# Separate semaphores for the first loads, and one group's feed-forward a tile later in the order

## The chip, the core and the metric

One core of one Trainium2 chip runs the whole program. The metric is the device time of one execution in microseconds (us), lower is better. A run of the kernel before is the median of three executions; one more execution is recorded by the hardware profiler, and that one has the rows shown below.

## What is computed

The input x is 2 x 1024 tokens of 128 channels, float32. A first block adds to x the normalised output of a small attention in which the 16 heads of one token attend to each other. Then six layers of windowed attention (16 heads of 64, windows of 32 tokens that look one window back) and a gated feed-forward run, and their normalised result is added to x.

```python
x = x + layernorm(head_attention(layernorm(x), Wqkv, Wproj, bproj))
h = layernorm(x)
for i in range(6):
    h = attn_layer(shift_tokens(h), Wqkv[i], q_scale[i], k_scale[i], Wo[i]) + h
    h = ffn_layer(shift_tokens(h), ln_g[i], ln_b[i], W1[i], b1[i], W2[i], b2[i]) + h
out = x + layernorm(h)

def ffn_layer(x, g, b, W1, b1, W2, b2):
    xn = (x - mean(x)) / sqrt(var(x) + 1e-5) * g + b
    a, gate = split(xn @ W1 + b1)
    return a * gelu(gate) @ W2 + b2
```

## The kernel before, in words

The program has three parts, one behind the other, each with one instruction stream per engine: TensorE (PE), VectorE (DVE), ScalarE (ACT), GpSimd (POOL) and SyncE (SP). Activations are kept transposed in SBUF, channels on the 128 partitions. 2048 tokens are 16 tiles of 128 tokens, and four tiles make a group of 512 tokens.

`first_attention` (lines 84 to 461) first issues its loads. SP issues x in four quarters (L159, `xin`), then the projection weight `wp_in` (L160) and bias `bp` (L161), the rope table, and the weights of the first two layers. ACT issues the identity matrix `ident` (L235), the weight `win` (L236) and a mask (L237). The four quarters of x count on one semaphore, `x_loaded` (64 when all are in), and `wp_in`, `bp`, `ident`, `win` and the mask on another, `w_loaded` (80 when all are in). PE waits for 80, transposes `win` (L417) and `wp_in` (L419), then waits for 64 and transposes the first group of x (L425). ACT copies the transposed weights out (`wT` L274, `wpT` L277) and then the group of x (L280). The first layer norm of group 0 follows: mean on PE (L407), centring on DVE (L318), square on ACT (L246), variance on PE (L413), logarithm and exponential on ACT (L251, L253), the product on POOL (L186), and the first projection on PE (L396). The other three groups of x are transposed and copied in between. Before its first centring DVE makes two bf16 copies of identity and mask (L368, L369).

`layers` (from line 570) runs 6 x 16 = 96 tiles and 6 x 4 = 24 groups in an order that a table sets. Step i of the order takes, for each kind of work in the tuple `STEP`, the tile or group whose turn it is: `LATE` says how many steps after its first tile a kind comes. The kinds of a tile are the projections `q`, `k`, `v`, the transposes `qT`, `kT`, the scores `S` (L973, L981), the transposed probabilities `PT` (L989) and the output `O` (L999). The kinds of a group are the output projection `W` (L1007, in two halves `W` and `W1`), `mean` (L1011), `var` (L1014), the three chunks `h0`, `h1`, `h2` of the first feed-forward product (L1018, L1019), and `y`, the second one (L1023). Each PE unit writes one of four PSUM slots, which `assign_slots` hands out in the order of the list; another engine empties the slot. The other engines walk the same steps with the same two functions, `tile_at` and `group_at`. ACT empties `PT` into `pT` and `O` into `oT_grp` (both L715), and runs the three GELUs of a group (L788), which need another activation table than the exponentials: one ACT_TABLE_LOAD stands ahead of them (L788) and one behind (L794). DVE adds the output projection to the stream (L868) and copies it, shifted, to `xsF` (L466, L467), centres (L877), scales (L882, L885), multiplies by the gate (L892) and adds the feed-forward (L898).

In what follows tile 95 is the last tile, group 23 the last group (tiles 92 to 95) and group 22 the last but one. "PT of tile 95" is the PE unit; `mean` of group 23 is the first PE unit of the last layer norm.

`finish` (from line 1029) normalises the four groups of the last layer, adds them to x, transposes back and stores. It starts when all engines have left `layers`.

```python
LATE = {"q": 0, "k": 0, "v": 1, "qT": 1, "kT": 1, "S": 1, "PT": 3, "O": 3, "W": 7, "mean": 8, "var": 8, "h0": 9, "h1": 9, "h2": 9, "y": 10, "W1": 7}
STEP = ("q", "PT", "k", "qT", "W", "O", "W1", "kT", "mean", "y", "v", "var", "h0", "h1", "h2", "S")
```

## Time and profile before

| what | us |
|---|---|
| three executions | 1807.38, 1810.22, 1822.75 |
| their median | 1810.22 |
| the profiled execution's own time | 1820.82 |
| the span of its trace | 1819.0 |
| mean granted clock of TensorE in it | 0.97 |

The profiled execution took 10.6 us more than the median of the three and lies within their spread; its own time is 1.8 us above its span. Times in rows count from the span's start. In a row of the timeline stand the start, the length, the engine, the line of the kernel, the operation, output and inputs, and in brackets how long the engine sat idle before it and what ended that.
### The profile page before, as it was taken

The page shows a single profiled execution, that of the slowest core. Times are in us where ns is not written, and L with a number is a line of the kernel's source. Part 1 is how long each engine was busy: PE and PEld are TensorE (multiplying, and loading weights), DVE is VectorE, ACT ScalarE, POOL GpSimd, SP SyncE. Part 2 cuts the span into 40 slices and gives each one's busy share as a digit, 9 for nine tenths or more (in the row PEclk, how much of TensorE's full clock was granted, in tenths as well). Part 3 has the DMA queues.
Part 4 walks back from the last instruction along what each step waited for, and adds up shares of the span by engine and source line. Part 5 has one row for each costly group of instructions (what it writes and reads, how often), then busy time and mean ns, then how long its engine had stood idle before and what let it go on. Part 6 is the DMA issues. An engine that isn't in the chain of part 4 may idle for free. (4 is left out here: it accounts for less than half of the span.)

```text
span 1819.0 us, 67475 instructions
## 1 busy us (share of the span) xinstructions
PE 1689.6 (93%) x30124; PEld 1048.6 (58%) x30124; DVE 1381.8 (76%) x1486; ACT 1038.0 (57%) x1357; POOL 1135.6 (62%) x578
## 2 busy tenths in 40 slices
PE   6775899999999998999999999999999999999986
PEld 4552465656665665566656565666656666665652
DVE  3872898887887878678878778788877887877832
ACT  2222565566566566566557556656756665765543
POOL 4772887666666666567666667666675665666611
PEclk9995899999999999999999999999999999999989
DMA  5000121122222113222213221213221222221210
GB/s 150 1 1 0 36 73 49 43 54 57 83 66 55 47 45 91 60 55 55 55 40 92 65 64 52 58 37 91 66 63 40 55 55 55 66 66 37 54 37 23
DMA packets 75892, 99.55 MB, mean 55 GB/s; under 512 B 22486, under 2 KB 35540, under 8 KB 75476
## 3 DMA queue, kind: packets, MB, share of 16 engines
q1 hardware_dynamic: 74916, 94.91, 19.1%
q8 instruction: 238, 3.90, 0.9%
q14 instruction: 50, 0.41, 0.1%
q10 hardware_dynamic: 688, 0.33, 0.1%
HBM read 18.64 MB, written 1.05 MB: 11 GB/s over the span
## 5 line engine op out<-in xcount | busy, mean ns | idle before, releaser
L679 POOL TENSOR_TENSOR rot<-rot 128x1024 f32<-128x1024 f32 x192 | 454.1, 2371 | 265.8 <-DVE rot L834 265.7
L685 POOL TENSOR_TENSOR rot<-rot,rsqrt 128x1024 f32<-128x1024 f32 x192 | 363.8, 1916 | 263.2 <-ACT rsqrt L730 263.2
L952 PE MATMUL ring<-w_qkv,xsA 128*128 128x512 f32 x768 | 374.1, 611 | 4.5 <-PEq L154 4.5
L721 ACT ACTIVATE squares<-ring 128x1024 f32<-128x1024 f32 x192 | 197.2, 1028 | 223.1 <-PE ring L952 222.9
L831 DVE TENSOR_TENSOR rot<-ring,rope_layer 128x1024 f32<-128x1024 f32 x192 | 234.8, 1223 | 67.5 <-ACT squares L721 54.9
L834 DVE TENSOR_TENSOR rot<-ring,rope_layer 128x1024 f32<-128x1024 f32 x192 | 233.3, 1215 | 0.0
L966 PEld LDWEIGHTS ring<-ident,rot 128*128 128x128 f32 x1536 | 177.2, 143 | 82.9 <-issue 67.4
L966 PE MATMUL ring<-ident,rot 128*128 128x128 f32 x1536 | 207.9, 279 | 15.4 <-DVE l_prob L854 7.9
L999 PEld LDWEIGHTS ring<-pT,v_win 64*64 64x64 f32 x9216 | 194.8, 138 | 47.1 <-issue 47.1
L842 DVE TENSOR_REDUCE ss<-squares 128x16 f32<-128x1024 f32 x192 | 220.4, 1190 | 0.2 <-issue 0.2
L999 PE MATMUL ring<-pT,v_win 64*64 64x32 f32 x9216 | 207.0, 223 | 14.6 <-issue 14.6
L715 ACT ACTIVATE oT_grp<-ring 128x1024 f32<-128x1024 f32 x96 | 98.5, 1026 | 188.2 <-PE ring L1007 161.8
L952 PEld LDWEIGHTS ring<-w_qkv,xsA 128*128 128x128 f32 x768 | 132.1, 191 | 110.1 <-issue 101.5
L999 PE MATMUL ring<-pT,v_tok 64*64 64x32 f32 x3072 | 193.5, 222 | 2.0 <-issue 1.9
L690 POOL TENSOR_TENSOR l_prob<-l_prob,rsum 128x1024 f32<-128x1024 f32 x96 | 182.8, 1905 | 12.8 <-DVE rsum L863 12.8
L849 DVE TENSOR_REDUCE nmax_l<-ring 128x16 f32<-128x1024 f32 x96 | 117.2, 1221 | 86.4 <-PE ring L981 86.3
L960 PE MATMUL ring<-w_qkv,xsA 128*128 128x512 f32 x384 | 182.1, 597 | 0.3 <-ACT qT L715 0.3
L1007 PE MATMUL ring<-oT_grp,w_o 128*128 128x512 f32 x384 | 174.9, 599 | 0.0
L999 PEld LDWEIGHTS ring<-pT,v_tok 64*64 64x64 f32 x3072 | 164.8, 139 | 1.3 <-issue 1.3
L981 PE MATMUL ring<-kT,qT 64*32 64x64 f32 x12288 | 148.2, 224 | 15.1 <-issue 15.1
L981 PEld LDWEIGHTS ring<-kT,qT 64*32 64x32 f32 x12288 | 143.6, 105 | 23.2 <-issue 17.0
L715 ACT ACTIVATE v_tok<-ring 128x1024 f32<-128x1024 f32 x96 | 98.0, 1021 | 91.3 <-PE ring L960 91.3
(122 smaller groups left out, 2422.3 us busy)
## 6 DMA issues: line engine op xcount, KB each, us to landing
v_win<-v_tok SPq DMA_DIRECT2D x384, 128.0 KB
v_win<-v_tok SPq DMA_DIRECT2D x384, 64.0 KB
w_qkv<-in_L_ffn_Wqkv SPq DMA_DIRECT2D x18, 512.0 KB, 6.4
w_o<-in_L_ffn_Wo SPq DMA_DIRECT2D x24, 128.0 KB, 3.4
w<-in_L_ffn_W SPq DMA_DIRECT2D x6, 341.0 KB
xin<-in_L_attn_x SPq DMA_DIRECT2D x4, 256.0 KB, 4.6
rope<-in_rope SPq DMA_DIRECT2D x1, 1024.0 KB, 6.6
out<-e_rows SPq DMA_DIRECT2D x4, 256.0 KB, 2.3
```

The source lines that it names most:

```text
L679: nc.gpsimd.tensor_tensor(rot[:, x, n % 2, :], rot[:, x, n % 2, :], rot2[:, x, :], ALU.add).then_inc(rot_ready[x], 1)
L685: nc.gpsimd.tensor_tensor(hv, hv, yv[:, x * HEADS:(x + 1) * HEADS, None].broadcast_to([P, HEADS, DH]), ALU.mult).then_inc(unit_ready[x], 1)
L690: nc.gpsimd.tensor_tensor(prob[:, n % 2], prob[:, n % 2], rs[:, n % 2, :, :, None].broadcast_to([P, NC, 2, 2 * WIN]), ALU.mult).then_inc(p ...
L715: nc.scalar.activation(out, unit(kind, n) if in_ is None else in_, ACT.Copy).then_inc(drained[slot(kind, n)], 1)
L721: nc.scalar.activation(sqr[:, x, :], unit("qk"[x], n), ACT.Square).then_inc(sq_ready[x], 1)
L831: nc.vector.tensor_tensor(heads(rot[:, x, n % 2, :]), heads(unit(kind, n)), table(0), ALU.mult).then_inc(t1_ready[x], 1)
L834: nc.vector.tensor_tensor(heads(rot2[:, x, :]), heads(unit(kind, n))[:, :, ::-1, :], table(1), ALU.mult).then_inc(drained[slot(kind, n)], 1)
L842: nc.vector.tensor_reduce(ss[:, x * HEADS:(x + 1) * HEADS], sqr[:, x, :].rearrange("p (h d) -> p h d", h=HEADS), AX.X, ALU.add).then_inc(s ...
L952: m = nc.tensor.matmul(ps[:, h * GT:(h + 1) * GT], c.xsA[:, tile_col(n):tile_col(n) + P], wt.qkv[:, layer % 2, f:f + GT], start=True, stop ...
L966: m = nc.tensor.transpose(ps[:, ch * P:(ch + 1) * P], rot[:, x, n % 2, ch * P:(ch + 1) * P], c.ident[:])
L981: m = nc.tensor.matmul(ps[32 * j:32 * j + 32, r * GT + ch * 64:r * GT + ch * 64 + 64], qT[64 * r:64 * r + 64, ch, 32 * j:32 * j + 32], kT[ ...
L999: m = nc.tensor.matmul(ps[64 * a:64 * a + 64, col:col + 32], window(n, j, r)[:, ch + a, :], pT[64 * r:64 * r + 64, ch + a, 32 * j:32 * j + ...
```

## The change

Two things are changed. In `first_attention` each quarter of x, the identity and `win` get a semaphore of their own; `w_loaded` counts what is left (`wp_in`, `bp` and the mask, 48). PE transposes group 0 of x first, then `win`, then goes on to the first layer norm; `wp_in` is transposed behind the last group of x. ACT copies in the same new order, and DVE centres group 0 ahead of its two bf16 copies. In `layers`, `group_at` puts `h0`, `h1`, `h2` and `y` of group 22 one step later, on every engine that asks it.

```diff
-        x_loaded, w_loaded, const_loaded = sem("x_loaded"), sem("w_loaded"), sem("p_const_loaded")
+        x_loaded = [sem(f"x_loaded{g}") for g in range(4)]
+        ident_loaded, win_loaded, w_loaded, const_loaded = (sem(n) for n in ("ident_loaded", "win_loaded", "w_loaded", "p_const_loaded"))
...
-                    sp.dma_start(xin[:, 4 * h:4 * h + 4, :], x_rows[:, 4 * h:4 * h + 4, :]).then_inc(x_loaded, 16)
+                    sp.dma_start(xin[:, 4 * h:4 * h + 4, :], x_rows[:, 4 * h:4 * h + 4, :]).then_inc(x_loaded[h], 16)
...
-                act.dma_start(c.ident[:], c.ident_dram).then_inc(w_loaded, 16)
-                act.dma_start(win[:], wqkv.rearrange("(a p) m -> p a m", p=P)).then_inc(w_loaded, 16)
+                act.dma_start(c.ident[:], c.ident_dram).then_inc(ident_loaded, 16)
+                act.dma_start(win[:], wqkv.rearrange("(a p) m -> p a m", p=P)).then_inc(win_loaded, 16)
...
-                act.wait_ge(wT_filled, 1)
-                nc.scalar.activation(wT[:].rearrange("p (c d h) -> p c d h", c=3, d=D1),
-                                     score_ps[:, 0, 0:QKV].rearrange("p (h c d) -> p c d h", h=H1, c=3), ACT.Copy).then_inc(wT_ready, 1)
-                act.wait_ge(wT_filled, 2)
-                nc.scalar.activation(wpT[:], score_ps[:, 1, 0:P], ACT.Copy).then_inc(wT_ready, 1)
                 for g in range(NG):
                     act.wait_ge(filled["xT"], g + 1)
                     nc.scalar.activation(c.x0[:, cols(g)], unit("xT", g), ACT.Copy).then_inc(drained[slot("xT", g)], 1)
                     if g == 0:
+                        act.wait_ge(wT_filled, 1)
+                        nc.scalar.activation(wT[:].rearrange("p (c d h) -> p c d h", c=3, d=D1),
+                                             score_ps[:, 0, 0:QKV].rearrange("p (h c d) -> p c d h", h=H1, c=3), ACT.Copy).then_inc(wT_ready, 1)
                         act.wait_ge(cleared, 3)
                         square(0, 0)
                         deviation(0, 0)
+                act.wait_ge(wT_filled, 2)
+                nc.scalar.activation(wpT[:], score_ps[:, 1, 0:P], ACT.Copy).then_inc(wT_ready, 1)
...
-                dve.wait_ge(w_loaded, 80)
+                centre(0, 0)
+                dve.wait_ge(ident_loaded, 16)
+                dve.wait_ge(w_loaded, 48)
                 nc.vector.tensor_copy(c.identb[:], c.ident[:]).then_inc(cast_ready, 1)
                 nc.vector.tensor_copy(c.mask[:], c.mask32[:]).then_inc(cast_ready, 1)
-                centre(0, 0)
...
-                pe.wait_ge(w_loaded, 80)
-                for j in range(3):
-                    m = nc.tensor.transpose(score_ps[:, 0, j * P:(j + 1) * P], win[:, j, :], c.ident[:])
-                m.then_inc(wT_filled, 1)
-                nc.tensor.transpose(score_ps[:, 1, 0:P], wp_in[:], c.ident[:]).then_inc(wT_filled, 1)
-                pe.wait_ge(cleared, 3)
+                pe.wait_ge(ident_loaded, 16)
                 for g in range(NG):
-                    pe.wait_ge(x_loaded, 64)
+                    pe.wait_ge(x_loaded[g], 16)
...
                     if g == 0:
+                        pe.wait_ge(win_loaded, 16)
+                        for j in range(3):
+                            m = nc.tensor.transpose(score_ps[:, 0, j * P:(j + 1) * P], win[:, j, :], c.ident[:])
+                        m.then_inc(wT_filled, 1)
+                        pe.wait_ge(cleared, 3)
                         mean(0, 0)
                         variance(0, 0)
+                pe.wait_ge(w_loaded, 48)
+                nc.tensor.transpose(score_ps[:, 1, 0:P], wp_in[:], c.ident[:]).then_inc(wT_filled, 1)
                 pe.wait_ge(wT_ready, 2)
...
+PUT_OFF = ("h0", "h1", "h2", "y")
+
+
 def group_at(i, kind):
     g, r = divmod(i - LATE[kind], TPG)
+    if kind in PUT_OFF and g == GROUPS - 2:
+        r -= 1
     return g if r == 0 and 0 <= g < GROUPS else None
```

TensorE at the start of `first_attention`, the kernel before (`score_ps` and `side_ps` are PSUM; what stands in brackets are the semaphores that the row waits for):

```order
L417 MATMUL score_ps<-ident,win 128x128 [waits w_loaded]
L417 MATMUL score_ps<-ident,win 128x128 x2
L419 MATMUL score_ps<-ident,wp_in 128x128
L425 MATMUL side_ps<-ident,xin 128x128 [waits x_loaded,p_cleared]
L425 MATMUL side_ps<-ident,xin 128x128 x3
L407 MATMUL side_ps<-x,ones_d 128x512 [waits side0_drained]
```

and the changed kernel:

```order
L422 MATMUL side_ps<-ident,xin 128x128 [waits x_loaded0,ident_loaded]
L422 MATMUL side_ps<-ident,xin 128x128 x3
L427 MATMUL score_ps<-ident,win 128x128 [waits win_loaded]
L427 MATMUL score_ps<-ident,win 128x128 x2
L409 MATMUL side_ps<-x,ones_d 128x512 [waits side0_drained,p_cleared]
L415 MATMUL side_ps<-sd,ones_d 128x512 [waits p_sq_ready]
L422 MATMUL side_ps<-ident,xin 128x128 [waits side0_drained,x_loaded1]
```

The transposes of group 0 of x stand ahead of those of `win` and wait for two loads instead of nine; the transpose of `wp_in` has gone from here to the place behind the fourth group of x.

ACT behind its first table load, up to the first evacuations of the projection, the kernel before:

```order
L274 ACTIVATE wT<-score_ps 128x384 [waits wT_filled]
L277 ACTIVATE wpT<-score_ps 128x128 [waits wT_filled]
L280 ACTIVATE x<-side_ps 128x512 [waits p_xT_filled]
L246 ACTIVATE sd<-xc 128x512 [waits side1_drained,p_cleared]
L251 ACTIVATE sd<-side_ps,eps 128x512 [waits p_var0_filled]
L253 ACTIVATE sd<-sd 128x512 [waits p_log_ready]
L280 ACTIVATE x<-side_ps 128x512 [waits p_xT_filled] x3
L295 ACTIVATE qkv<-qkv_ps 128x384 [waits qkv_filled] x2
```

and the changed kernel:

```order
L276 ACTIVATE x<-side_ps 128x512 [waits p_xT_filled]
L279 ACTIVATE wT<-score_ps 128x384 [waits wT_filled]
L247 ACTIVATE sd<-xc 128x512 [waits side1_drained,p_cleared]
L252 ACTIVATE sd<-side_ps,eps 128x512 [waits p_var0_filled]
L254 ACTIVATE sd<-sd 128x512 [waits p_log_ready]
L276 ACTIVATE x<-side_ps 128x512 [waits p_xT_filled] x3
L285 ACTIVATE wpT<-score_ps 128x128 [waits wT_filled]
L296 ACTIVATE qkv<-qkv_ps 128x384 [waits qkv_filled] x2
```

The copy of `wpT` now stands between the copies of the last three groups of x and the first `qkv`.

ACT near the end of `layers`, the kernel before. The first row empties O of tile 94; `pT` is PT of tile 95, the second `oT_grp` is O of tile 95, the GELUs are those of group 22, and `f_sd` is the square of group 23:

```order
L715 ACTIVATE oT_grp<-ring 128x8x128 [waits O_filled_l]
L788 ACT_TABLE_LOAD [waits slot3_drained,w_ffn_loaded]
L788 ACTIVATE gelu<-ring,b 128x512 [waits h0_filled_l]
L788 ACTIVATE gelu<-ring,b 128x512 [waits slot1_drained,w_ffn_loaded,h1_filled_l]
L788 ACTIVATE gelu<-ring,b 85x512 [waits slot1_drained,w_ffn_loaded,h2_filled_l]
L794 ACT_TABLE_LOAD
L715 ACTIVATE pT<-ring 128x1024 [waits PT_filled_l,O_filled_l]
L715 ACTIVATE oT_grp<-ring 128x8x128 [waits O_filled_l]
L774 ACTIVATE f_sd<-f_xn 128x512 [waits slot3_drained]
```

and the changed kernel:

```order
L724 ACTIVATE oT_grp<-ring 128x8x128 [waits O_filled_l]
L724 ACTIVATE pT<-ring 128x1024 [waits PT_filled_l,O_filled_l]
L724 ACTIVATE oT_grp<-ring 128x8x128 [waits O_filled_l]
L797 ACT_TABLE_LOAD [waits slot3_drained,w_ffn_loaded]
L797 ACTIVATE gelu<-ring,b 128x512 [waits h0_filled_l]
L797 ACTIVATE gelu<-ring,b 128x512 [waits slot1_drained,w_ffn_loaded,h1_filled_l]
L797 ACTIVATE gelu<-ring,b 85x512 [waits slot2_drained,w_ffn_loaded,h2_filled_l]
L803 ACT_TABLE_LOAD
L783 ACTIVATE f_sd<-f_xn 128x512 [waits slot3_drained]
```

PT and O of tile 95 stand ahead of the GELUs and of both table loads.

TensorE behind O of tile 95, the kernel before: `y` of group 22 (`hidden`), the output projection of group 23 (`oT_grp`), and its mean and variance:

```order
L1023 MATMUL ring<-hidden,w 128x512 [waits slot1_drained,slot0_drained]
L1023 MATMUL ring<-hidden,w 128x512 [waits slot0_drained]
L1023 MATMUL ring<-hidden,w 128x512 [waits slot2_drained]
L1007 MATMUL ring<-oT_grp,w_o 128x512 [waits slot1_drained,slot2_drained]
L1007 MATMUL ring<-oT_grp,w_o 128x512 x7
L1011 MATMUL ring<-xsF,ones_d 128x512 [waits xsF_ready,slot3_drained]
L1014 MATMUL ring<-f_sd,ones_d 128x512 [waits f_sq_ready,slot1_drained]
```

and the changed kernel, with the three chunks of group 22's first product ahead (`f_xn`):

```order
L1027 MATMUL ring<-f_xn,w 128x512 [waits f_xn_ready,slot2_drained]
L1028 MATMUL ring<-f_xn,w 128x512
L1027 MATMUL ring<-f_xn,w 128x512 [waits f_xn_ready,slot3_drained]
L1028 MATMUL ring<-f_xn,w 128x512
L1027 MATMUL ring<-f_xn,w 85x512 [waits f_xn_ready,slot1_drained]
L1028 MATMUL ring<-f_xn,w 85x512
L1016 MATMUL ring<-oT_grp,w_o 128x512 [waits slot0_drained]
L1016 MATMUL ring<-oT_grp,w_o 128x512 x7
L1032 MATMUL ring<-hidden,w 128x512 [waits slot2_drained]
L1032 MATMUL ring<-hidden,w 128x512 [waits slot3_drained]
L1032 MATMUL ring<-hidden,w 128x512 [waits slot1_drained]
L1020 MATMUL ring<-xsF,ones_d 128x512 [waits xsF_ready,slot3_drained]
```

The six rows of `f_xn` stood ahead of PT of tile 95 before; `y` of group 22 now stands behind the output projection of group 23 and ahead of its mean.

## Rows read from the trace of the kernel before

**Rows 1.** The page: busy us of each engine, share of the span, instructions.

```profile
PE 1689.6 (93%) x30124; PEld 1048.6 (58%) x30124; DVE 1381.8 (76%) x1486; ACT 1038.0 (57%) x1357; POOL 1135.6 (62%) x578
```

**Rows 2.** The timeline from 0 to 45 us, all engines: start, length, instruction, idle before.

```profile
0.74 2.10 SPq L159 DMA_DIRECT2D xin<-in_L_attn_x  x4
...
1.19 0.45 ACTq L236 DMA_DIRECT2D win<-in_L_attn_Wqkv  x1
...
3.43 0.43 SPq L161 DMA_DIRECT2D bp<-in_L_attn_bproj  x1
...
8.09 0.90 PE L417 MATMUL score_ps<-ident,win 128*128 128x128 f32 x3 [8.09 <-DMA bp<-in_L_attn_bproj]
...
9.00 1.06 PE L425 MATMUL side_ps<-ident,xin 128*128 128x128 f32 x4
...
9.42 0.27 ACT L277 ACTIVATE wpT<-score_ps 128x128 f32<-128x128 f32 x1
...
10.75 2.08 PE L407 MATMUL side_ps<-x,ones_d 128*128 128x512 f32 x2 [0.69 <-ACT x L280]
...
17.70 1.55 ACT L280 ACTIVATE x<-side_ps 128x512 f32<-128x512 f32 x3
...
19.36 1.53 PE L396 MATMUL qkv_ps<-wT,xn 128*128 128x384 f32 x4 [0.79 <-POOL xn L186]
```

**Rows 3.** DMA issues of the first 1.2 us: KB each, us from issue to landing.

```profile
xin<-in_L_attn_x SPq DMA_DIRECT2D x1, 256.0 KB, 3.2
...
win<-in_L_attn_Wqkv ACTq DMA_DIRECT2D x1, 192.0 KB, 3.8
...
ident<-in_ident ACTq DMA_DIRECT2D x1, 64.0 KB, 2.0
```

**Rows 4.** DMA issues of the first 4 us, same columns.

```profile
bp<-in_L_attn_bproj SPq DMA_DIRECT2D x1, 0.5 KB, 4.6
```

**Rows 5.** The timeline of TensorE, 1747.9 to 1751 us.

```profile
1747.96 1.69 PE L989 MATMUL ring<-ident,l_prob 128*128 128x128 f32 x8
...
1750.87 0.39 PE L999 MATMUL ring<-pT,v_win 64*64 64x32 f32 x5 [1.22 <-issue]
```

**Rows 6.** The timeline of TensorE from 1755 to 1790 us, in pieces.

```profile
1755.67 2.07 PE L1018 MATMUL ring<-f_xn,w 128*128 128x512 f32 x2
...
1762.34 0.93 PE L989 MATMUL ring<-ident,l_prob 128*128 128x128 f32 x7
...
1765.65 0.44 PE L999 MATMUL ring<-pT,v_win 64*64 64x32 f32 x8 [2.28 <-issue]
...
1769.22 4.30 PE L1023 MATMUL ring<-hidden,w 128*128 128x512 f32 x6
...
1773.37 7.03 PE L1007 MATMUL ring<-oT_grp,w_o 128*128 128x512 f32 x16
...
1782.23 1.10 PE L1011 MATMUL ring<-xsF,ones_d 128*128 128x512 f32 x2 [1.84 <-DVE xsF L467]
```

**Rows 7.** The timeline of POOL, ACT and DVE, 1731 us to the end.

```profile
1753.34 1.90 POOL L690 TENSOR_TENSOR l_prob<-l_prob,rsum 128x1024 f32<-128x1024 f32 x1 [9.81 <-DVE rsum L863]
...
1763.24 1.28 ACT L794 ACT_TABLE_LOAD   x1
...
1764.53 1.02 ACT L715 ACTIVATE pT<-ring 128x1024 f32<-128x1024 f32 x1
...
1781.66 0.42 DVE L467 COPY xsF<-xT 64x512 f32<-64x512 f32 x1
```

**Rows 8.** Stretches of 4 us near the end: busy time of each engine, granted clock, DMA.

```profile
1752.00:1756.00 4.00, 2.99 (x97) 2.79 (x93) 1.22 (x2) 0.19 (x1) 1.90 (x1) 0.50 0.19 56
...
1768.00:1772.00 4.00, 4.00 (x55) 2.39 (x49) 0.00 (x0) 1.02 (x1) 0.00 (x0) 0.50 0.01 4
...
1772.00:1776.00 4.00, 4.00 (x11) 1.84 (x10) 0.75 (x1) 0.00 (x0) 0.00 (x0) 0.97 0.00 0
...
1788.00:1792.00 4.00, 3.20 (x5) 1.42 (x6) 0.62 (x2) 0.65 (x1) 0.00 (x0) 0.66 0.00 0
```

## The prediction

> **What bounds the kernel now.** I read the page first: TensorE is busy 93% of the span, the next engine 76% [rows 1]. Between the start and the last tiles TensorE sets the time, and the change touches nothing there, so it can only pay where TensorE stands still for something else. There are two such places, the first 20 us and the last 70 us, and I read the timeline of both.
>
> At the start TensorE does nothing until 8.09 us, and what releases it is the landing of the bias `bp` [rows 2]: issued at 3.43 us, landed 4.6 us later, so at 8.03 us [rows 2, 4]. What the first group of x needs is there much earlier: its quarter of x is issued at 0.74 and lands 3.2 us later, at 3.94; the identity takes 2.0 us; `win`, issued at 1.19, takes 3.8 and is there at 4.99 [rows 2, 3]. The chain that follows is one of single instructions: x transposed from 9.00, mean from 10.75, and so on to the first projection at 19.36 [rows 2].
>
> Near the end, TensorE has run out of projections and each unit waits for ACT or DVE. O of tile 94 ends where h0 of group 22 begins, at 1755.67; PT of tile 95 begins at 1762.34, O of tile 95 at 1765.65, `y` of group 22 at 1769.22, the output projection of group 23 at 1773.37, its mean at 1782.23 [rows 6]. Everything behind the mean (variance, feed-forward of group 23, `finish`) is one chain to the end. So the end of the kernel moves with the start of that mean.
>
> **The start, step by step.** TensorE can begin 0.06 us after the landing at 3.94, as it did after `bp` (8.03 to 8.09), so at 4.00. From the transposes of x to the mean it is 10.75 - 9.00 = 1.75 us [rows 2], the copy on ACT included, which makes 5.75. The transposes of `win` now stand between them. The four of x are issued in 0.85 us (the four transposes ahead take 8.09 to 9.00, with a little for the start), so TensorE is free at 4.85; `win` is in at 4.99, its three transposes take about 0.64 at that pace from 5.05, to 5.7, and with the write behind them I let the mean begin at 5.85. That is 4.9 us earlier than 10.75. ACT copies `wT` while TensorE runs the mean, which lasts 2.08 us [rows 2]: hidden. DVE's two casts, now behind the centring, wait for `bp` at 8.03; in the new timeline that is about when the centring ends, and DVE's next work comes only behind the first projection, some 6 us later: nothing.
>
> One wait is new. The first projection waits for both transposed weights, and the copy of `wpT` now stands on ACT behind the three copies of x, which end at 17.70 + 1.55 = 19.25 in the old timeline; the copy takes 0.27 [rows 2], so the projection would begin at about 19.55 instead of 19.36, 0.2 us later. Queued behind the waiting projection are all of TensorE's tiles, so it counts in full. The transpose of `wp_in` itself is hidden: TensorE issues it while ACT still copies x, and `bp` is long in. Sum of the start: 4.9 - 0.2 = **4.7 us**. Bounds: 5.0 if the transposes of `win` and the new wait hide completely (5.75 instead of 5.85, and no 0.2), 3.8 if `win` lands a microsecond later. A shift here is passed on, since the part behind it waits only for engines; the loads of the layers are issued without a wait and are used after 180 us.
>
> **The end, step by step.** I lay the same pieces in the new order, from 1755.67 where O of tile 94 ends.
>
> PT of tile 95 comes first. Its input is ready at 1755.24, when POOL's last product ends [rows 7]. For PT and the ACT copy until O starts I take the same piece of tile 94, which ran in just this manner: 1747.96 to 1750.87, 2.91 us [rows 5]. In the kernel before this piece took 1765.65 - 1762.34 = 3.31 us, because ACT was still at its GELUs and at the table load of 1763.24, and `pT` began only at 1764.53 [rows 6, 7]. O of tile 95 takes 1769.22 - 1765.65 = 3.57 us. So O ends at 1755.67 + 2.91 + 3.57 = 1762.15. Then h0 to h2 of group 22: 1762.34 - 1755.67 = 6.67 us, to 1768.82. Then the output projection, 16 matmuls in 7.03 us, to 1775.85. Then `y`, 6 matmuls: before they took 1773.37 - 1769.22 = 4.15 us, partly at the lower clock (granted 0.50 from 1768 to 1772 [rows 8]); behind the projection the clock is up, and at 7.03/16 = 0.44 us each they take 2.6 us, to 1778.45.
>
> The mean waits for the DVE copies. Before, the last of them ended at 1782.08 [rows 7], and the mean began at 1782.23, 1.83 us behind the end of the projection (1780.40). In the new order the copies would allow it at 1775.85 + 1.83 = 1777.68, and `y` is late next, by 0.8 us. So the mean begins at 1778.45 instead of 1782.23, **3.8 us** earlier. In words: 0.4 from ACT, 1.55 from `y` at the higher clock, and 1.85 from `y` standing where TensorE stood idle for DVE.
>
> What else moved: the GELUs and both table loads now run beside h and the output projection. ACT has no other work until the square of group 23. DVE's gates follow h2 by one GELU and one product, while the projection on TensorE lasts 7 us, so they are through before DVE's own addition of the projection at 1775.9. DVE's addition of `y` is one pass over 512 columns and falls beside the mean (1.10 us for its two matmuls [rows 6]), just hidden; without that cover the centring would come later by up to its own length.
>
> The load of the table can be weighed against a rule. The row of 1763.24 lasts 1.28 us and the copy behind it begins 0.01 us after its end [rows 7]. The Trainium skill, "ScalarE: Activation LUTs", section "What ACT_TABLE_LOAD costs", gives 1283 ns for the load and about 1380 ns more of draining at every switch. By the page a load taken off the chain would give back some 1.4 us more than I count; by the row there is no such drain here, and the sum stays with the row.
>
> **Sum.** 4.7 + 3.8 = 8.5 us. Against the profiled execution that is 1820.82 - 8.5 = 1812.3; its span is 1.8 us shorter than its time, and this rest is not changed. The median of the runs is 1810.22, so the forecast is 1801.7, or 0.47% faster.
>
> **The unknown: TensorE's clock at the end.** h of group 22 ran its first matmuls at the lower clock (two of them in 2.07 us, where the mean at 1782.23 takes 1.10 for two) and the rest at the higher [rows 6]. The granted clock was 0.50 while O of tile 94 ran, and it was 0.50 in 1768 to 1772 while O of tile 95 ended and `y` began, though TensorE is shown busy all of the time; 0.97 in the next 4 us, with `y` and the projection [rows 8]. Now both O stand close together, and h follows. Low bound of the cost: both O and all of h at the higher clock. O of a tile takes about half, 1.8 us less; h takes 12 x 0.44 = 5.3, 1.4 less; and the low stretch in the feed-forward of group 23 (0.66 in 1788 to 1792 [rows 8]) goes too, some 1.5 us less: 4.7 us in all. High bound: all of h low, 12 x 0.88 = 10.5 us, 3.9 more. I take the row of h as it was, since it also followed an O.
>
> The Trainium skill, "TensorE: Matmul & The Clock Gate", section "What's actually happening", says that the default state is throttled and that recent activity of the array releases it. By that rule a second O behind the first gives no more release than the first did, and h begins cold; the granted 0.50 through both O agrees. It makes the two cases below likelier than their opposite.
>
> **The rivals.**
> 1. The clock comes back only behind h of group 22. For it: 0.50 through both O. Against: h after O of tile 94 recovered in its first third. 3.9 us of the end are lost: 1801.7 + 3.9 = 1805.6.
> 2. Slower than before: the clock stays low from PT of tile 95 through the projection and `y` of group 22. Then h costs 3.9 more, the projection 7.0 more, `y` 2.6 more, 13.5 together; less the 8.5 gained that is 5.0 us slower, 1815.2. It decides against the change once more than 8.5 us are lost, that is when the low stretch reaches beyond the middle of the projection (3.9 + 4.6). Against it: dense 512-column matmuls brought the clock up within 4 us twice in rows 6 and 8.
> 3. The clock is better than before: 4.7 us more, 1797.0. For it: the gap of TensorE between projection and mean is filled now. Against: nothing in the rows shows an O at the higher clock here.
> 4. The change at the start does not do what it says: quarter 0 of x is not used earlier, because its load lands with the others when nine loads share the DMA engines, or a shift of the start is taken back in the first attention. Then only the end pays: 1810.22 - 3.8 = 1806.4. Against it is the landing time of 3.2 us, which the old semaphore only hid.
>
> **How the numbers follow.** Forecast 0.50; rival 1 0.20, rival 2 0.07, rival 3 0.13, rival 4 0.10. The runs of the kernel before lie between 2.8 us below and 12.5 us above their median, so each case has some spread of its own. The range is 1795 to 1811: from rival 3 with 2 us below it, to rivals 1 and 4 with 4 to 5 us above them; rival 2 and some spread are left out. About 1% is what a measurement of this kernel can tell from no change; that is 18.1 us. Every case lies inside it, and only spread between runs, or effects I have not seen, leads outside: faster by over 1% 0.05, within 1% 0.92, slower by over 1% 0.03.
>
> **What would show it.** In the changed profile TensorE's first row is the transposes of x at about 4.0 us, released by x and not by `bp`; the mean follows at 5.8 and the first projection at 14.7, released by ACT's copy of `wpT`. At the end `pT` of tile 95 follows `oT_grp` of tile 94 with no table load between, `y` of group 22 begins where the projection of group 23 ends, and from the end of O of tile 94 to the mean of group 23 it is 22.8 us, where it was 26.6. A first transpose near 8 us would make the first half wrong; a piece of 26 us or more from O to the mean, with half clock in the projection, would make the second half wrong.

## The result, and the profile after

The changed kernel takes 1810.45 us (median of 22 executions, 1802.49 to 1815.89), the kernel before 1817.18 us (22 executions, 1807.38 to 1829.46). The ratio is 0.9958, 95% interval 0.9944 to 0.9972: 7.6 us faster, with 5.1 to 10.2 in the interval (the two medians by themselves are 6.7 us apart). The three executions shown ahead of the prediction had a median of 1810.22, 7 us under what 22 of them give.

The profiled executions differ by more than the medians: spans of 1804.5 and 1819.0 us, 14.5 us apart. The page's row of busy engines answers to [rows 1]:

```profile
PE 1681.8 (93%) x30124; PEld 1044.0 (58%) x30124; DVE 1382.3 (77%) x1486; ACT 1038.0 (58%) x1357; POOL 1136.3 (63%) x578
```

The instructions are the same in number; TensorE is busy for 7.8 us less, and the rest of the 14.5 is idle time that went. The timelines tell where each part was won. The start of the changed kernel, all engines, answers to [rows 2]:

```profile
4.13 1.09 PE L422 MATMUL side_ps<-ident,xin 128*128 128x128 f32 x4 [4.13 <-DMA xin<-in_L_attn_x]
...
5.22 0.90 PE L427 MATMUL score_ps<-ident,win 128*128 128x128 f32 x3
...
6.00 2.05 PE L409 MATMUL side_ps<-x,ones_d 128*128 128x512 f32 x2
...
13.16 1.27 POOL L187 TENSOR_TENSOR xn<-xc,sd 128x512 f32<-128x512 f32 x1 [10.14 <-ACT sd L254]
...
14.50 0.27 ACT L285 ACTIVATE wpT<-score_ps 128x128 f32<-128x128 f32 x1
14.82 1.56 PE L398 MATMUL qkv_ps<-wT,xn 128*128 128x384 f32 x4 [0.74 <-ACT wpT L285]
```

TensorE's first work is now x, released by its own quarter at 4.13 and no longer by `bp` at 8.09, and the first projection begins at 14.82 instead of 19.36: 4.54 us. In the last row the releaser is ACT's copy of `wpT`, not POOL as before: POOL's product was done at 14.43, 0.39 us ahead.

The tail of TensorE answers to [rows 5, 6]:

```profile
1742.42 0.53 PE L1008 MATMUL ring<-pT,v_win 64*64 64x32 f32 x10 [2.12 <-issue]
...
1743.53 1.94 PE L998 MATMUL ring<-ident,l_prob 128*128 128x128 f32 x8 [0.37 <-POOL l_prob L699]
1746.69 0.44 PE L1008 MATMUL ring<-pT,v_win 64*64 64x32 f32 x8 [1.22 <-issue]
...
1751.02 2.07 PE L1027 MATMUL ring<-f_xn,w 128*128 128x512 f32 x2
...
1757.91 7.03 PE L1016 MATMUL ring<-oT_grp,w_o 128*128 128x512 f32 x16
1764.78 2.74 PE L1032 MATMUL ring<-hidden,w 128*128 128x512 f32 x6
1767.36 1.02 PE L1020 MATMUL ring<-xsF,ones_d 128*128 128x512 f32 x2
1769.97 1.10 PE L1023 MATMUL ring<-f_sd,ones_d 128*128 128x512 f32 x2 [1.59 <-ACT f_sd L783]
1773.90 2.05 PE L1027 MATMUL ring<-f_xn,w 128*128 128x512 f32 x2 [2.84 <-DVE f_xn L894]
```

The first row is the end of O of tile 94; then PT and O of tile 95, h of group 22, the projection of group 23, `y` of group 22 and the mean of group 23, the last three without a gap; then its variance and its h. The other engines there answer to [rows 7]:

```profile
1745.56 1.02 ACT L724 ACTIVATE pT<-ring 128x1024 f32<-128x1024 f32 x1 [1.35 <-PE ring L998]
...
1752.17 1.28 ACT L797 ACT_TABLE_LOAD   x1
...
1766.14 0.42 DVE L471 COPY xsF<-xT 64x512 f32<-64x512 f32 x1
1767.56 0.75 DVE L907 SCALAR_TENSOR_TENSOR xT<-ring,b,xT 128x512 f32<-128x512 f32 x1 [0.99 <-PE ring L1032]
1768.47 0.69 DVE L886 TENSOR_TENSOR f_xn<-xsF,ring 128x512 f32<-128x512 f32 x1 [0.17 <-PE ring L1020]
```

No table load stands between `oT_grp` of tile 94 and `pT` of tile 95 any more; DVE's copies for the mean end at 1766.56, and `y` is what holds the mean to 1767.36. Before, the mean followed the copies by 0.15 us, so the lateness is 0.65 us (0.77 forecast). DVE's addition of `y` ends at 1768.31, just ahead of the centring at 1768.47. Stretches of 4 us (columns as in [rows 8]: engines' busy time, granted clock, DMA):

```profile
1748.00:1752.00 4.00, 3.64 (x89) 2.97 (x86) 0.00 (x0) 0.87 (x1) 0.00 (x0) 0.50 0.00 0
1752.00:1756.00 4.00, 4.00 (x8) 1.74 (x7) 0.60 (x1) 2.12 (x3) 0.00 (x0) 0.71 0.02 4
1756.00:1760.00 4.00, 4.00 (x10) 1.60 (x9) 1.65 (x3) 2.56 (x3) 0.00 (x0) 1.00 0.00 0
...
1772.00:1776.00 4.00, 2.10 (x3) 1.09 (x4) 1.24 (x2) 1.73 (x2) 0.00 (x0) 0.50 0.00 0
```

Half clock from PT of tile 95 (the stretch before the first has 0.50 too) to the first third of h, full clock through projection and `y`: the clock of the forecast, not that of rivals 1 to 3.

**Two fixed points for every run.** Executions of one kernel differ by 9 to 22 us where ten or more were timed, and the profiled ones differ most in the long part in the middle. So I cut each profiled execution at the first projection and at DVE's addition of group 22's projection, which stands ahead of everything that the second half of the change moves. The experiments' kernels are included; they come below.

| kernel | first projection | from there to the addition | addition to mean of 23 | addition to the end |
|---|---|---|---|---|
| before | 19.36 | 1711.3 | 51.6 | 88.3 |
| after | 14.82 | 1704.2 | 48.3 | 85.4 |
| after, once more | 13.41 | 1704.6 | 49.2 | 86.8 |
| start only | 15.15 | 1710.7 | 50.0 | 89.2 |
| end only | 19.20 | 1703.9 | 49.2 | 86.7 |
| semaphores only | 18.84 | 1709.0 | 49.7 | 88.8 |
| `y` later | 13.74 | 1704.7 | 48.6 | 86.1 |
| `wpT` early | 15.04 | 1702.5 | 47.7 | 84.4 |
| gaps of group 23 filled | 15.20 | 1718.5 | 47.8 | 87.2 |
| gaps of O filled | 15.72 | 1708.5 | 46.4 | 83.1 |
| fillers and `wpT` early | 13.73 | 1700.7 | 46.6 | 84.1 |
| pad of three, twice | 13.98, 14.08 | 1716.6, 1713.5 | 48.4, 48.3 | 85.8, 85.5 |
| thirty matmuls more | 13.92 | 1740.2 | 46.1 | 82.8 |

The 14.5 us of the two profiled executions are 4.5 at the start, 7.1 in the middle and 2.9 at the end. The change touches nothing in the middle, and the profiled execution of before lies 3.6 us above its kernel's median (1820.82 against 1817.18), that of after 4.1 us below (1806.35 against 1810.45): 7.7 us, about this middle. The column of the middle does fall into two sets: 1709.0 to 1711.3 with the old end, 1702.5 to 1704.7 in the five executions of after, end only, `y` later and `wpT` early. The rest doesn't bear that out. Gaps of group 23 filled has the code of after up to the addition and 1718.5 there. End only has 1703.9, and 7 us of middle with 3 of end would be a ratio near 0.9945, where it was timed at 0.9998 (below); its profiled execution was 1.8 us under its median, that of start only 5.7 over. What makes the middle up is shown further down.

### The profile page after: what moved, and what is told of

The parts are those of the page before. It is cut to its first block and busy times, and to the rows that moved or that the text cites. A ratio compares the mean times of both kernels' runs of the same rounds, so it can differ in the third digit from the quotient of the medians.

```text
span 1804.5 us, 67476 instructions
## 1 busy us (share of the span) xinstructions
PE 1681.8 (93%) x30124; PEld 1044.0 (58%) x30124; DVE 1382.3 (77%) x1486; ACT 1038.0 (58%) x1357; POOL 1136.3 (63%) x578
## 5 line engine op out<-in xcount | busy, mean ns | idle before, releaser
L975 PEld LDWEIGHTS ring<-ident,rot 128*128 128x128 f32 x1536 | 177.2, 143 | 83.1 <-issue 68.4
L1008 PE MATMUL ring<-pT,v_win 64*64 64x32 f32 x9216 | 205.3, 222 | 13.4 <-issue 13.3
L858 DVE TENSOR_REDUCE nmax_l<-ring 128x16 f32<-128x1024 f32 x96 | 117.3, 1222 | 86.8 <-PE ring L990 86.8
L990 PEld LDWEIGHTS ring<-kT,qT 64*32 64x32 f32 x12288 | 143.7, 105 | 22.9 <-issue 16.4
```

The source lines that it names most:

```text
L975: m = nc.tensor.transpose(ps[:, ch * P:(ch + 1) * P], rot[:, x, n % 2, ch * P:(ch + 1) * P], c.ident[:])
L990: m = nc.tensor.matmul(ps[32 * j:32 * j + 32, r * GT + ch * 64:r * GT + ch * 64 + 64], qT[64 * r:64 * r + 64, ch, 32 * j:32 * j + 32], kT[ ...
L1008: m = nc.tensor.matmul(ps[64 * a:64 * a + 64, col:col + 32], window(n, j, r)[:, ch + a, :], pT[64 * r:64 * r + 64, ch + a, 32 * j:32 * j + ...
```

## The experiments

**The two halves apart.** Start only takes the second half of the change out, end only is the kernel before with that half alone. Their edits against after and before:

```diff
-    if kind in PUT_OFF and g == GROUPS - 2:
-        r -= 1
```

```diff
+    if kind in PUT_OFF and g == GROUPS - 2:
+        r -= 1
```

> The change at the start alone, group 22 in its old place. If the two halves add up and the rest of the difference between the two profiles (7.1 us between the first projection and the last layer) is spread between executions, the first projection begins at 14.8 us, from DVE's addition of the projection of group 22 to the end of the span it is 88.3 us as before, and the time is about 4.5 us below the kernel before (ratio 0.9975, with an interval of 0.003 each way). If the earlier start speeds the middle as well, the stretch from the first projection to that addition is near the 1704.2 us of the changed kernel's profile, not the 1711.3 us of the kernel before, and the ratio is about 0.994.

> Group 22's feed-forward one tile later alone, the start as before. Theory of two halves: first projection at 19.4 us, from DVE's addition of the projection of group 22 to the end 85.4 us as in the changed kernel (88.3 before), ratio about 0.9984. Rival: the end gains only because the clock happened to lie well in the one profile; then this stretch is 87 to 89 us here.

Measured: start only 1811.07 us (12 executions), ratio to the kernel before 0.9976 (0.9959 to 0.9993), or 4.4 us. End only 1813.42 us (12), ratio 0.9998 (0.9977 to 1.0019). The start shows by itself. The end doesn't: its interval reaches from a gain of 4.2 us to a loss of 3.5, so it neither shows nor excludes 3 us. What shows the end is the table: with the old order the stretch from the addition to the end is 88.3, 89.2 and 88.8 us (mean 88.8), with the new one and nothing else changed in the tail 85.4, 86.7, 84.4, 86.8, 85.8 and 85.5 (mean 85.8). No old one is below any new one: 3.0 us. Of these 1.9 are won ahead of the mean of group 23 (50.4 against 48.5 in the same kernels) and 1.1 behind it: in start only and semaphores only the variance of group 23 ran at the lower clock (4.8 and 4.7 us to the next unit, 3.9 in before and after).

**The new wait, and `y` three steps later.** `wpT` early moves the second weight's transpose and copy back ahead of the first mean, so that the projection waits for POOL alone. `y` later puts `y` of group 22 behind the variance of group 23, so that the mean isn't late for it.

```diff
-                act.wait_ge(wT_filled, 2)
-                nc.scalar.activation(wpT[:], score_ps[:, 1, 0:P], ACT.Copy).then_inc(wT_ready, 1)
+                        act.wait_ge(wT_filled, 2)
+                        nc.scalar.activation(wpT[:], score_ps[:, 1, 0:P], ACT.Copy).then_inc(wT_ready, 1)
...
-                pe.wait_ge(w_loaded, 48)
-                nc.tensor.transpose(score_ps[:, 1, 0:P], wp_in[:], c.ident[:]).then_inc(wT_filled, 1)
+                        pe.wait_ge(w_loaded, 48)
+                        nc.tensor.transpose(score_ps[:, 1, 0:P], wp_in[:], c.ident[:]).then_inc(wT_filled, 1)
```

```diff
-        r -= 1
+        r -= 3 if kind == "y" else 1
```

> As the changed kernel, but wp_in is transposed right behind the variance of group 0, and ACT copies it right behind its deviation, ahead of the copies of the other groups of x. If the wait of the first projection for that copy costs what the trace shows (0.25 us: POOL's product ends at 14.43, the projection starts at 14.82 behind ACT's copy, and 0.14 us of it is the usual hand-over), the projection starts at 14.6 us, released by POOL. Rival: ACT's copy ahead of the three x copies makes those late, and the transposes of x with them; the projection does not wait for them, so it would show only in the second group's norm. The total moves by less than runs can tell.

> As the changed kernel, but y of group 22 three steps later instead of one, so that it stands behind the variance of group 23, where TensorE sat idle 2.8 us for DVE. If y on the path (0.8 us ahead of the mean) and the fall of the clock in that idle gap are what is left, the mean comes 1.8 us behind the projection instead of 2.6, the feed-forward of group 23 runs wholly at the higher clock (its first four matmuls in 1.9 us instead of 3.6), and the stretch from the addition of group 22's projection to the end is 85.4 - 0.8 - 1.7 = 82.9 us. Rival: y takes the gap but h0 of group 23 then waits for it, and the clock falls in the gap between mean and variance instead: 84.6 us or more.

Measured: `wpT` early 1808.01 us (12), ratio 0.9962 (0.9940 to 0.9985); `y` later 1810.19 (12), ratio 0.9971 (0.9952 to 0.9990). Neither is told apart from after. With `wpT` early POOL does release the projection, 0.15 us behind its product instead of 0.39:

```profile
13.62 1.27 POOL L187 TENSOR_TENSOR xn<-xc,sd 128x512 f32<-128x512 f32 x1 [10.61 <-ACT sd L254]
...
15.04 1.21 PE L398 MATMUL qkv_ps<-wT,xn 128*128 128x384 f32 x3 [0.29 <-POOL xn L187]
```

Against the 0.39 of after the wait costs 0.24 us, as predicted. But the product itself came 0.46 us later, and the projection is at 15.04. `y` later was a miss:

```profile
1767.05 1.10 PE L1020 MATMUL ring<-xsF,ones_d 128*128 128x512 f32 x2 [1.77 <-DVE xsF L471]
1769.68 2.05 PE L1023 MATMUL ring<-f_sd,ones_d 128*128 128x512 f32 x2 [1.53 <-ACT f_sd L783]
1771.52 3.26 PE L1032 MATMUL ring<-hidden,w 128*128 128x512 f32 x6
1774.62 1.04 PE L1027 MATMUL ring<-f_xn,w 128*128 128x512 f32 x2
```

The mean waits for DVE alone, but the clock falls behind the two gaps of 1.77 and 1.53 us that now stand close together: the variance takes 2.05 us where after has 1.10, `y` 3.1 to the next unit instead of 2.6, and h of group 23 starts 1.3 us later behind the addition (56.2 against 54.8). h itself then takes 5.2 us at full clock instead of 7.4, so the end lies at 86.1 us, between the 85.4 and 86.8 of the two executions of after. As cover in front of the mean `y` is worth about what its lateness costs.

**Semaphores alone.** The loads keep their own semaphores, but TensorE and ACT take their old order, and the end is as before. TensorE's added lines; ACT's copies go back in the same way.

```diff
+                pe.wait_ge(win_loaded, 16)
+                for j in range(3):
+                    m = nc.tensor.transpose(score_ps[:, 0, j * P:(j + 1) * P], win[:, j, :], c.ident[:])
+                m.then_inc(wT_filled, 1)
+                pe.wait_ge(w_loaded, 48)
+                nc.tensor.transpose(score_ps[:, 1, 0:P], wp_in[:], c.ident[:]).then_inc(wT_filled, 1)
+                pe.wait_ge(cleared, 3)
                 for g in range(NG):
...
```

> Own semaphores for the quarters of x, the identity and win, but all instructions in the order of the kernel before (win, wp_in, then x), and group 22 in its old place. If the order is what pays and the semaphores only allow it, TensorE transposes win at about 5.2 us, stands at wp_in until its semaphore (with the bias on it) is full at 8.1, and the first x is transposed at 8.2 instead of 9.0: the first projection at 18.5, a gain of 0.8 of the 4.5 us. Rival: the semaphores alone give the gain, first projection near 15.

Measured: 1818.41 us in one execution.

```profile
5.29 0.88 PE L420 MATMUL score_ps<-ident,win 128*128 128x128 f32 x3 [5.29 <-DMA win<-in_L_attn_Wqkv]
8.22 0.48 PE L423 MATMUL score_ps<-ident,wp_in 128*128 128x128 f32 x1 [2.05 <-DMA bp<-in_L_attn_bproj]
8.49 1.06 PE L429 MATMUL side_ps<-ident,xin 128*128 128x128 f32 x4
18.84 1.62 PE L398 MATMUL qkv_ps<-wT,xn 128*128 128x384 f32 x4 [0.33 <-POOL xn L187]
```

The transposes of `win` go early, then TensorE stands in front of `wp_in` until `bp` is in, with x queued behind it, and 0.5 us is left of the gain. So the semaphores alone don't pay. That the order alone wouldn't either is argued and not run: the transposes of x need the identity, which counted on one semaphore with `bp`.

**What keeps the clock low in the tail.** Two explanations for half clock through PT and O of tile 95: the small matmuls of O don't count as activity, or TensorE's gaps between the units bring it down. Gaps of O filled puts 512-column matmuls with an unused result into the slot that is written next, where TensorE would stand still; gaps of group 23 filled does so behind the mean and the variance.

```diff
                     ps = ring[:, s, :]
+                    for _ in range({("PT", 94): 3, ("O", 94): 3, ("PT", 95): 1, ("O", 95): 3}.get((kind, n), 0)):
+                        nc.tensor.matmul(ps[:, 0:GT], c.ones_d[:], c.x0[:, 0:GT], start=True, stop=True)
```

```diff
+                    for _ in range({("var", 23): 3, ("h0", 23): 6}.get((kind, n), 0)):
```

> As the changed kernel, with matmuls of no use (512 columns) in the idle gaps around the last two O: 3 ahead of PT of tile 94, 3 ahead of O of tile 94, 1 ahead of PT of tile 95, 3 ahead of O of tile 95. If it is the idle gaps that keep the clock down, both O take about 2 us instead of 4.3, and h of group 22 5.3 us instead of 6.9: the end is 4 to 6 us shorter. If the small matmuls of O themselves do not hold the clock up, O stays near 3.6 us each and the end changes by less than 1 us either way.

> As the changed kernel, with matmuls of no use in the slots that are about to be written: 3 of 512 columns ahead of the variance of group 23 and 6 ahead of its h0, where TensorE stands idle 1.6 and 2.8 us. If idleness in these gaps makes the clock fall, h0 to h2 of group 23 then run at 0.43 us a matmul from the start and the stretch from the addition of group 22's projection to the end is 1.5 to 1.9 us shorter, 83.5 to 83.9 us. If the low clock there has another cause, the stretch stays at 85.4 us.

Measured: gaps of O filled 1809.11 us (5), ratio 0.9947 (0.9930 to 0.9965). Timeline of TensorE and its stretches:

```profile
1750.30 1.10 PE L1000 MATMUL ring<-ident,l_prob 128*128 128x128 f32 x8
1751.23 2.74 PE L954 MATMUL ring<-x,ones_d 128*128 128x512 f32 x6
1753.90 0.32 PE L1010 MATMUL ring<-pT,v_win 64*64 64x32 f32 x8
...
1755.90 1.13 PE L1029 MATMUL ring<-f_xn,w 128*128 128x512 f32 x2
```

```profile
1748.25:1752.25 4.00, 3.99 (x81) 2.64 (x74) 0.01 (x1) 1.78 (x2) 1.90 (x1) 1.00 0.02 4
1752.25:1756.25 4.00, 4.00 (x134) 2.67 (x133) 0.00 (x0) 0.48 (x2) 0.00 (x0) 1.00 0.01 4
```

O of tile 95 takes 1753.90 to 1755.90, 2.0 us, where it takes 4.3 in after, at a granted clock of 1.00; h follows at full clock in 5.3 us instead of 6.9. So O does keep the clock up when nothing stands still around it (O of tile 93, between dense units, takes 2.0 us at 1.00 in every profile, before included). The explanation by small matmuls falls, that by gaps stands. But the 2.3 us that O gained aren't all clock. O of tile 95 in after has a stop of its own behind the 101st of its 128 matmuls, of the kind that the next run is about:

```profile
1750.03 0.32 PE L1008 MATMUL ring<-pT,v_win 64*64 64x32 f32 x2 [0.36 <-issue]
```

In before the same unit took 3.57 us, at half clock too (0.50 from 1765.38 on) but without a stop. So the clock is worth 1.6 us (3.57 to 2.0) and the stop 0.76, and the fillers took away both. The prediction's third rival put the price of the full clock at 4.7 us; here the mean comes 1.9 us earlier and the end 2.4 us, because the fillers are a little longer than the gaps: O of tile 95 starts 3.6 us behind its PT instead of 3.2.

Gaps of group 23 filled was my miss: 1812.15 us (10), ratio 0.9971 (0.9955 to 0.9988). One float32 matmul of 512 columns is two rows in the trace, so six fillers are

```profile
1785.81 5.31 PE L954 MATMUL ring<-x,ones_d 128*128 128x512 f32 x12
1790.95 1.02 PE L1029 MATMUL ring<-f_xn,w 128*128 128x512 f32 x2
```

5.1 us in a gap of 2.8. h of group 23 ran at full clock, 1.02 us a pair instead of 2.05, and yet started 2.4 us later behind the addition than in after; the end of that kernel is 1.8 us later.

**Thirty small matmuls ahead of the layers.** In both kernels TensorE stops inside rows of small matmuls with "issue" as the releaser, that is, waiting for nothing that the profile shows. Waits of TensorE of the changed kernel from 200 to 1700 us (us in total, times, longest); the kernel before has 13.4 and 12.0 in these two:

```profile
PE ring L990 <- issue: 13.2, 10, 2.1
PE ring L1008 <- issue: 11.9, 16, 2.8
```

I counted TensorE's records from its first: these stops, in all kernels, stand at the same place modulo 256 (193 to 195), whatever instruction is there. The page has a row of the queue that brings instructions:

```profile
q8 instruction: 238, 3.90, 0.9%
```

238 packets of 16.4 KB for 61109 records of TensorE, one per 257: the stops lie where a new block of instructions begins. The Trainium skill, "Runtime: NRT & Kernel Launch", section "Instruction fetch mechanics", gives blocks of 256 instructions and calls the crossing of a boundary mostly hidden; here the place agrees, and 25 us in 1500 are not hidden. To see whether it is place or program that stops TensorE I shifted the stream by 120 instructions (a float32 matmul is two passes, each a weight load and a matmul).

```diff
+                for _ in range(30):
+                    nc.tensor.matmul(ring[:, 3, 0:GT // 8], c.ones_d[:], c.x0[:, 0:GT // 8], start=True, stop=True)
                 for kind, n in ORDER:
```

> As the changed kernel, with 30 small matmuls (64 columns, into a slot that is written over later) ahead of the first unit of the layers; nothing else moves and no output changes. It is for the stops of TensorE in the middle of a row of small matmuls that no wait in the program explains: 1.5 us behind the 120th of the 128 score matmuls of tile 95, and 2.1 us behind the 111th matmul of O of tile 94. If they come from fetching TensorE's instructions, they sit at fixed places in the stream, and come 30 matmuls earlier, behind about the 90th and the 81st. If they come from data or a semaphore, they stay where they are.

Measured: 1838.83 us in one execution, 20.7 us over the median of before beside it (1818.13). 13.0 us are the added matmuls themselves. The stops grew too (the same view; 41.1 us in these rows, 25.1 in after):

```profile
PE ring L992 <- issue: 23.4, 16, 2.0
PE ring L1010 <- issue: 12.6, 20, 1.4
...
PE ring L963 <- issue: 5.1, 3, 1.9
```

The place modulo 256 stayed, and with it the stops went to other instructions. Where I looked for them I was wrong: 120 instructions are 60 rows of matmuls and not 30, and S of tile 95 and O of tiles 94 and 95 had no stop at all.

That makes this run a second look at the tail, with no filler in it:

```profile
1777.77 1.73 PE L1000 MATMUL ring<-ident,l_prob 128*128 128x128 f32 x7 [3.91 <-POOL l_prob L699]
...
1784.50 2.07 PE L1029 MATMUL ring<-f_xn,w 128*128 128x512 f32 x2
```

O of tile 95 runs from 1780.93 to 1784.50, at half clock, and takes 3.57 us as in before. The mean comes 46.1 us behind the addition and the end 82.8, as early as with the fillers (46.4 and 83.1), here because the stops are gone from the last tiles and h takes 6.3 us. With 13 us of other costs the run was too coarse to price the stops, so a smaller shift followed.

**Three small matmuls, the kernel unaltered, and both small gains together.** Pad of three is the edit above with `range(3)`, on the changed kernel: 12 instructions. Fillers and `wpT` early joins two edits shown above.

> The changed kernel with three small matmuls (64 columns, result unused) ahead of the first unit of the layers, which is 12 instructions of TensorE more in front of all tiles; the arithmetic of the tail is unaltered. Theory (TensorE stops at every 256th instruction of its stream, wherever that falls): the stop inside O of tile 94 comes 6 matmuls earlier in its row (after 105 of 128 instead of 111), the one in S of tile 95 after 115 of 128 instead of 121 counted with their two passes, sum of such stops unaltered at 29 us within 3, span as the changed kernel's within its spread of 6 us. Rival (the stops belong to something in the program, a wait or a data path): they stay at 111 and 121.

> The changed kernel unaltered, timed beside the two below on one chip. Expected as measured before: ratio to the kernel before 0.996 (0.994 to 0.998). The theory (its middle part differs from execution to execution, start and end do not): first projection at 14.8 us within 0.2, and from DVE's addition of group 22's projection to the mean of group 23 about 48.3 us within 0.5; the middle anywhere from 1702 to 1711 us. The rival (this change made the middle faster by 7 us): middle at 1704 within 1 again.

> Both small gains in one kernel: the weight's second transpose early, and dense matmuls with an unused result ahead of PT and O of tiles 94 and 95. Theory of the clock (gaps of TensorE bring it down in the tail): both O at the higher clock in 2.1 us each, from the addition to the mean of group 23 46.3 us (48.3 unaltered) and 83.0 to the span's end, ratio to the kernel before 0.9945, that is some 2 us below the changed kernel of this call. Rival (what one execution showed of the tail was chance): O in 4.4 us again, no difference from the changed kernel beside it.

> The kernel of the run before once more, timed: its profiled execution took 1818.2 us, where the changed kernel's took 1806.6 in that call. Theory (12 more instructions ahead of all tiles move TensorE's stops to worse places: 36.7 us of them instead of 26.7 to 29.2): some 8 to 10 us of the gain are gone, ratio to the kernel before 1.001 (0.998 to 1.003). Rival (one slow execution; the change's gain does not depend on where the instructions lie): ratio 0.996 to 0.997 as for the changed kernel.

Pad of three, the stops in the tail; the rows of after stand below it:

```profile
1746.84 0.34 PE L992 MATMUL ring<-kT,qT 64*32 64x64 f32 x14 [0.94 <-issue]
```

```profile
1735.91 0.32 PE L990 MATMUL ring<-kT,qT 64*32 64x64 f32 x8 [1.52 <-issue]
```

In the scores of tile 95, 8 matmuls of 128 are left behind the stop in after and 14 with the pad: six fewer done, as 12 instructions of which half are matmuls must give. In O of tile 94 the stop moved from behind 111 matmuls to behind 105. So the place in the stream decides, not the program. The sum I had wrong: I expected it unaltered at 29 us, and it grew, because new stops came into the projections (L963) and transposes (L977), which had next to none (window 200 to 1700):

```profile
PE ring L992 <- issue: 13.0, 11, 1.9
PE ring L1010 <- issue: 12.2, 14, 2.9
PE ring L963 <- issue: 7.4, 8, 1.6
...
PE ring L977 <- issue: 4.2, 7, 0.8
```

36.8 us in these four rows against 25.1 in after. The single execution took 1818.20 us. Timed, the pad gives 1817.47 us (12), ratio to the kernel before 1.0019 (1.0000 to 1.0038), where after has 0.9958 and, once more beside the pad's first run, 0.9961 (0.9945 to 0.9978; 1808.77 us, 12). The added matmuls take 1.5 us, and 1.0019 - 0.9960 of 1815 is 10.7 us (some 6 to 15 with the two intervals): twelve instructions ahead of the layers undo as much as the change gains. Its own two stretches stay won (first projection 13.98 and 14.08, end 85.8 and 85.5). Before with the same pad was not run, so how the two kernels compare at another place of the boundaries is not shown. The stops of 190 to 1790 us, all together, are 29.2 and 26.7 us in the two profiles of after and 36.7 and 33.0 in the two with the pad, 7 us more in the mean.

Why three matmuls do this I can give as a reckoning from the trace, not as a run: in after every stop of over 0.3 us ends 8.9 us or more behind the beginning of the instruction 512 places earlier, and no two blocks in a row pass in under 8.3. If two blocks take at least about 9 us to bring (an estimate from these rows), a stop comes where two blocks are used up faster, and that hangs on how the boundaries cut the dense stretches. Laying the boundaries of after elsewhere by this rule gives more stops for 12 and for 120 instructions than for none, and puts the place that before and after share among the better ones. The tail shows the same from another side: O of tile 94 lasts 5.05 us in six executions at a mean granted clock of 0.53 to 0.99, with a stop of 0.70 to 2.39 us in it. What a faster clock gives there, the stop takes back.

**What the middle is made of.** With the stops in view the middle can be taken apart. For the 13 profiled executions other than that with thirty matmuls more I took the time from the first unit of the layers to the addition, the time that the granted clock was at 0.50 before it (from 190 us on) and the sum of TensorE's stops (190 to 1790 us). Five of them:

| execution | layers to the addition | clock at 0.50 | stops |
|---|---|---|---|
| before | 1547.9 | 30.7 | 28.3 |
| after | 1545.4 | 23.9 | 29.2 |
| after, once more | 1541.8 | 17.1 | 26.7 |
| fillers and `wpT` early | 1537.8 | 13.7 | 24.5 |
| gaps of group 23 filled | 1556.8 | 37.5 | 34.2 |

All 13 follow 1506 + 0.41 x low clock + 1.07 x stops with no rest over 3.0 us (correlation 0.96). With only the stops that lie ahead of the addition the factors are about 0.45 and 1.2, with no rest over 1.6 us. It is a fit and not an experiment: stops cost about their own length, a microsecond at half clock some 0.4, and both differ from one execution to the next in kernels whose code is the same there.

The kernel unaltered was partly a miss for me: its first projection was at 13.41 us (14.8 within 0.2 expected) and its mean 49.2 us behind the addition (48.3 within 0.5), and the middle was 1704.6, which was the sign of the rival. What speaks against that rival is the timing of end only, and the 1718.5 of gaps of group 23 filled.

Fillers and `wpT` early: 1807.35 us (9), ratio 0.9954 (0.9929 to 0.9979), against 0.9961 of after beside it. O took 2.0 us again and the mean came 46.6 us behind the addition (46.3 expected), so what the fillers do in the tail was no chance (that it is clock and stops together, not clock alone, stands above); the end came 84.1 us behind it, 1 us worse than expected. As a version that beats after by 2 us it isn't shown: the intervals are wider than that.

## Why the prediction was right or wrong

Both mechanisms were right, and the change gained 7.6 us where 8.5 were forecast. Three steps failed: the time that the sum starts from (1810.22, measured 1817.18), the term for O of tile 95 (3.57 us, measured 4.33), and the sentence that about 1% is what can be told from no change, with the 0.92 put on it (22 executions of each resolved 0.14%).

- **The start, 4.7 us forecast.** Right. 4.54 in the profiled executions; over all that have the changed order of the start without `wpT` early, the first projection lies between 13.41 and 15.72, mean 14.5, against 19.36 and 19.20: 4.8. Start only is 4.4 us faster by its timing. The single steps: x at 4.13 (4.00), `win` at 5.22 (5.05), mean at 6.00 (5.85), the new wait 0.24 (0.2), `wpT` as the releaser as said. What I had not seen are the 2.3 us of spread: the variance takes 2.08 us in one execution and 1.12 in the next (below).
- **The end, 3.8 us forecast.** The mechanism was right and the size was 3.0, of which only 1.9 came ahead of the mean. From the end of O of tile 94 to the mean I forecast 22.8 us instead of 26.6, and it is 24.2 (24.2 to 25.5 in the six executions with the new order and no filler, `y` later and thirty more aside). The term that failed is O of tile 95, "3.57 us" as in before: it takes 4.33. The clock isn't the reason, it was 0.50 through that unit in both. What is new is the stop behind its 101st matmul. In before the 12 rows of h stood between O of tile 94 and this unit, and from the boundary in the one O to that in the other it was 12.9 us (1755.09 to 1767.97); now it is 7.6 us (1742.42 to 1750.03). With thirty matmuls more, where nothing stops it, the unit takes 3.57 us again. The prediction put stops of the instruction stream at nothing, though its rows 5 and 6 stand beside one (1.01 us in O of tile 94). PT is 3.16 (2.91), h 6.89 (6.67), POOL's product is 0.37 late, the projection 6.87 (7.03), `y` 2.58 (2.6). The last two came out as worked, and the lateness of `y` at 0.65 us (0.77).
- **The clock.** That h begins low and recovers after its first third was right, and rivals 1, 2 and 3 did not come. The reason that I gave was wrong where I cited the Trainium skill's "TensorE: Matmul & The Clock Gate" for it: I let a second O give "no more release than the first did". With the gaps around it filled, O itself runs at a granted 1.00. The rule (recent activity releases the clock) agrees with both runs; I had looked at the kind of work and not at the gaps of 1.2 and 2.3 us between it. Rival 3 had against it that no row shows an O at the higher clock; O of tile 93 of the same trace is one (2.0 us, granted 1.00), 10 us ahead of the rows that I read.
- **The table load.** `pT` of tile 95 follows its PT with no table load in between, as forecast. The row of 1752.17 lasts 1.28 us as before, and nothing is late for it, since it lies beside h; so this trace can't price a drain behind it.
- **The sum and the base.** 8.5 us or 0.47% forecast, 7.6 us or 0.42% measured (0.28 to 0.56). The predicted time of 1801.7 is 8.75 us too low all the same, just inside the range, because the step "the median of the runs is 1810.22" took three executions for the kernel: 22 give 1817.18. I had the profiled execution at 1820.82 beside it, and a range that only leaned on the three.
- **What can be told from no change.** I put 0.92 on within 1% and called that what a measurement can tell. That it lies within 1% came out, but 22 executions on each side give an interval of 0.14% to either side, and tell 0.42% from nothing with ease. The chance should have been split at what many executions resolve, and then most of it belonged to faster.
- **Rival 4**, the start taken back later, did not come: from the first projection to the first unit of the layers it is 161.3 to 165.6 us in the kernels of either start, 158.9 in the profiled after alone.
- **The middle**, of which the prediction said "the change touches nothing there", differed by 7.1 us in the two profiles; the timing of end only and the 1718.5 of gaps of group 23 filled speak against a gain there by the change. These 7.1 us between the two profiles are 4.5 in the first attention (163.4 against 158.9, where one more execution of after has 162.8) and 2.5 in the layers, by the sum above 2.8 from the clock and 1.0 less from stops. The first attention was shorter once by its clock: in the 40 us or so ahead of the layers the others have one stretch of 41 us or more at a granted 0.50, the profiled after has 30.7 us at 0.50 with 6.8 us at 1.00 in between. At 0.4 us for each of these 10 us that is about 4 (an estimate by the fit above). Why it came back there once is left open.

## What to carry to other kernels

Look for the first instruction of an in-order engine and for what it really waits: a semaphore shared by many loads makes it wait for the last, and splitting it pays only when the engine's order is changed with it. In a tail where units wait for each other, move work with no reader close by into the gap ahead of the critical unit, and count gaps as a cost twice, since the clock of what follows was lower behind them here. And before a gain or loss under 1% is put down to the change, shift the stream of the densest engine by a few instructions and see how much the time moves by itself.
